# Patch embedding with image normalisation: pixel and tile loads interleaved, nine pixel pieces, totals of 80 images first, 20 early tokens

**Profiler page.** How to read it: one execution, slowest core, us unless ns; L and a number is a source line. 1 busy time by engine, 2 the same in 40 slices (tenths; PEclk the granted TensorE clock), 3 DMA queues, 4 the chain that set the end, 5 groups by cost and what they waited for, 6 DMA issues and landing times. The chain is left out here.

```text
span 914.1 us, 27036 instructions
## 1 busy us (share of the span) xinstructions
PE 816.5 (89%) x7876; PEld 751.3 (82%) x7889; DVE 727.9 (80%) x2874; ACT 600.5 (66%) x1378; POOL 581.3 (64%) x670
## 2 busy tenths in 40 slices
PE   3569999999699999999999999249999999999994
PEld 2569999999488888989889999238999999999983
DVE  5779999999678777777777778737888888888872
ACT  2658999999544444444444444038899898989982
POOL 3429999999204655666656557705666666687764
PEclk9779999999799999999999999669999999999997
DMA  9957988984414333322222222322332323233320
GB/s 357 426 204 271 327 305 286 332 292 172 146 32 127 98 87 93 89 77 68 68 73 74 70 70 59 98 56 64 86 88 83 90 76 86 76 90 85 90 71 5
DMA packets 74800, 122.20 MB, mean 134 GB/s; under 512 B 14845, under 2 KB 63359, under 8 KB 72026
## 3 DMA queue, kind: packets, MB, share of 16 engines
q1 hardware_dynamic: 60058, 98.06, 32.3%
q0 software_dynamic: 14080, 22.55, 8.2%
q10 hardware_dynamic: 576, 0.54, 0.2%
HBM read 85.77 MB, written 36.29 MB: 134 GB/s over the span
## 5 line engine op out<-in xcount | busy, mean ns | idle before, releaser
L807 POOL DMA_INDIRECT rows_by_expert<-attn_payload,attn_row_index x192 | 194.5, 1013 | 162.6 <-DVE attn_row_index L1060 108.4
L1406 POOL DMA_INDIRECT out<-ffn_out_rows,ffn_rows x184 | 201.6, 1096 | 108.0 <-DVE ffn_x_n L1467 64.9
L618 PE MATMUL bank<-tok_scaled_weights,tok_x_row 128*128 128x128 f32 x1216 | 144.8, 276 | 4.0 <-DVE tok_scaled_weights L539 3.5
L618 PEld LDWEIGHTS bank<-tok_scaled_weights,tok_x_row 128*128 128x128 f32 x1216 | 140.6, 192 | 7.4 <-DVE tok_scaled_weights L539 6.1
L1435 ACT ACTIVATE ffn_gelu<-bank,b_sb 128x256 f32<-128x256 f32 x368 | 143.8, 481 | 2.6 <-PE bank L1536 2.6
L406 POOL TENSOR_SCALAR tok_scaled_weights<-tok_w,tok_gamma 128x128 f32<-128x128 f32 x169 | 116.7, 700 | 23.1 <-PE bank L603 19.3
L1552 PE MATMUL bank<-w_hi,ffn_gelu_hi 128*128 x736 | 131.1, 219 | 0.0
L1484 DVE TENSOR_TENSOR ffn_gelu_lo<-ffn_gelu,ffn_gelu_hi 128x1024 f16<-128x1024 f32 x92 | 112.7, 1225 | 22.7 <-ACT ffn_gelu_hi L1446 20.6
L1554 PE MATMUL bank<-w_hi,ffn_gelu_lo 128*128 x736 | 130.3, 219 | 0.0
L1553 PE MATMUL bank<-w_lo,ffn_gelu_hi 128*128 x736 | 130.2, 219 | 0.0
L336 ACT ACTIVATE tok_scaled_weights<-tok_w,tok_gamma 128x128 f32<-128x128 f32 x355 | 115.6, 388 | 19.1 <-PE bank L603 8.9
(11 more groups left out here) (206 smaller groups left out, 1976.1 us busy)
## 6 DMA issues: line engine op xcount, KB each, us to landing
tok_x_row<-x_tiles SPq DMA_DIRECT2D x13, 3328.0 KB, 12.3
ffn_rows<-rows_by_expert SPq DMA_DIRECT2D x92, 132.0 KB, 2.2
hnT<-x_img SPq DMA_DIRECT2D x8, 1352.0 KB, 22.2
h_rows<-tok_h_row SPq DMA_DIRECT2D x13, 832.0 KB, 13.1
attn_h_in<-h_rows SPq DMA_DIRECT2D x64, 117.0 KB
attn_w_ffn_f<-w SPq DMA_DIRECT2D x8, 512.0 KB, 3.9
attn_h_in<-h_rows SPq DMA_DIRECT2D x128, 26.0 KB
rows_by_expert<-attn_payload,attn_row_index POOLq DMA_INDIRECT x192
```

The source lines that it names most:

```text
L618: last = nc.tensor.matmul(o, tile(t, k), wg[:, t % 4, k, :], start=False, stop=k == TILES_IN - 1 and i == n - 1)
L807: nc.gpsimd.indirect_dma_start(out=kept.by_expert[:, :], out_offset=bass.IndirectOffsetOnAxis(ap=idx[0:n, b % 4, 3 * j + k:3 * j + k + 1], ...
L1406: nc.gpsimd.indirect_dma_start(out=out[:, :], out_offset=bass.IndirectOffsetOnAxis(ap=pay[:, j % SLOT_UNROLL, k, D + 3:D + 4].bitcast(I32) ...
```

**Starting point.**

- median of 3 runs: 915.21 us (915.11 to 915.66)
- profiled execution: 916.01 us, its span 914.1 us
- busy, share of the span: PE 89%, PE weight load 82%, VectorE (DVE) 80%, ScalarE (ACT) 66%, GpSimd (POOL) 64%
- mean granted TensorE clock: 0.958
- DMA engines, mean over the span: 134 GB/s; 319 to 430 GB/s in each 10 us up to 50 us

**Reference program.**

```python
lu, ru, ld, rd = _shifts(x)                      # x: (128, 2, 104, 104)
concat = jnp.concatenate((x, lu, ru, ld, rd), axis=1)
mean = jnp.mean(concat, axis=(1, 2, 3), keepdims=True)
var = jnp.var(concat, axis=(1, 2, 3), keepdims=True)
normed = (concat - mean) * jax.lax.rsqrt(var + EPS)
normed = normed * gamma[None] + beta[None]
y = conv(normed, W, window_strides=(8, 8)) + b   # 13 x 13 = 169 tokens of 128 values
h = y
h = h + attention(layernorm(h), ...)
h = h + experts(layernorm(h), ...)
```

**Patch.** The first two tile rows are loaded in two parts each, of 7 and 6 tokens, with semaphores of their own for the first parts. The order of loads becomes: pixel pieces 0 to 3, 7 tokens of row 0, pieces 4 and 5, the other 6 tokens, pieces 6 to 8, row 1 in its two parts. The last piece of 16 images becomes two of 8. The first totals cover 80 images in place of 64, the second 48. Six groups (20 tokens) are early in place of five (17): five before the sums and one behind. The sums are multiplied by a column of 3/PIXELS, so that they give the mean and mean square at once, and the VectorE operations behind them are reordered.

```diff
-IMAGE_CHUNKS = 8
+CHUNK_AT = [0, 16, 32, 48, 64, 80, 96, 112, 120, IMAGES]
+IMAGE_CHUNKS = len(CHUNK_AT) - 1
...
+        FIRST_CHUNKS = 5
...
-        AHEAD = 5
+        AHEAD = 6
+        ROW_BEGINS = 7
...
+                def load_x(row, first=0, last=GRID):
+                    n, of_row = TILES_IN * IMAGES, row * GRID
+                    return sp.dma_start(x[:, row % 2, first * n:last * n],
+                                        x_dram[:, (of_row + first) * n:(of_row + last) * n])
...
-                load_x(0)
-                for c in range(4, IMAGE_CHUNKS):
+                load_x(0, 0, ROW_BEGINS).then_inc(s_xa[0], 16)
+                image_chunk(4)
+                image_chunk(5)
+                load_x(0, ROW_BEGINS).then_inc(s_x[0], 16)
+                for c in range(6, IMAGE_CHUNKS):
                     image_chunk(c)
-                load_x(1)
+                load_x(1, 0, ROW_BEGINS).then_inc(s_xa[1], 16)
+                load_x(1, ROW_BEGINS).then_inc(s_x[1], 16)
...
+                nc.gpsimd.memset(share5[:, :], 3.0 / PIXELS).then_inc(s_set, 1)
...
-                    b = slice(half * IMAGES // 2, (half + 1) * IMAGES // 2)
+                    chunks = [FIRST_CHUNKS, IMAGE_CHUNKS][half]
+                    b = slice(half * CHUNK_AT[FIRST_CHUNKS], CHUNK_AT[chunks])
...
-                    if c == IMAGE_CHUNKS // 2:
+                    if c == FIRST_CHUNKS:
                         totals(0)
...
-                then(nc.vector.tensor_scalar(s12[:, 0:1], sum_ps, 0.6 / PIXELS, None, ALU.mult))
-                nc.vector.tensor_scalar(s12[:, 2:3], ssq_ps, 0.6 / PIXELS, TOK_EPS, ALU.mult, ALU.add)
-                then(nc.vector.tensor_tensor(s12[:, 3:4], s12[:, 0:1], s12[:, 0:1], ALU.mult))
-                then(nc.vector.tensor_tensor(s12[:, 4:5], s12[:, 2:3], s12[:, 3:4], ALU.subtract))
-
-                then(nc.vector.tensor_scalar(s12[:, 5:6], s12[:, 4:5], TOK_EPS, None, ALU.max))
+                then(nc.vector.tensor_copy(s12[:, 0:1], sum_ps))
+                then(nc.vector.scalar_tensor_tensor(out=s12[:, 4:5], in0=s12[:, 0:1], scalar=s12[:, 0:1], in1=ssq_ps,
+                                                    op0=ALU.mult, op1=ALU.subtract))
+
+                nc.vector.tensor_scalar(sv[:, 0:1], s12[:, 0:1], -1.0, None, ALU.mult)
+                then(nc.vector.tensor_scalar(s12[:, 6:7], s12[:, 4:5], -1.0, TOK_EPS, ALU.mult, ALU.add))
+                then(nc.vector.tensor_scalar(s12[:, 5:6], s12[:, 6:7], TOK_EPS, None, ALU.max))
                 dve.wait_ge(s_pow, 1)
-                nc.vector.tensor_scalar(sv[:, 0:1], s12[:, 0:1], -1.0, None, ALU.mult)
...
-                    if at == 0:
+                    if j < 2 and at + n <= ROW_BEGINS:
+                        pe.wait_ge(s_xa[j], 16)
+                    elif at == 0 or j < 2:
                         pe.wait_ge(s_x[j % 2], 16 * (j // 2 + 1))
...
-                for q in range(GROUPS):
+                for q in range(AHEAD - 1):
                     early_products(q)
                 pe.wait_ge(s_sums, 4)
-                five = kept.col(C_MULT + 4)
-                nc.tensor.matmul(sum_ps, sums[:, 0, :], five, start=True, stop=True)
-                nc.tensor.matmul(ssq_ps, sums[:, 1, :], five, start=True, stop=True).then_inc(s_sum_ps, 1)
-                for q in range(GROUPS, AHEAD):
-                    early_products(q)
+                pe.wait_ge(s_set, SET)
+                nc.tensor.matmul(sum_ps, sums[:, 0, :], share5[:, :], start=True, stop=True)
+                nc.tensor.matmul(ssq_ps, sums[:, 1, :], share5[:, :], start=True, stop=True).then_inc(s_sum_ps, 1)
+                early_products(AHEAD - 1)
```

More of the change, by code:

```diff
@@ L155, in tokens @@
         EDGE = TOKENS - INNER
-        PER_CHUNK = IMAGES // IMAGE_CHUNKS
+        FIRST_CHUNKS = 5
         x_img = hnT[:, :].rearrange("p (b t) -> p b t", t=TOKENS)
@@ L192, in tokens @@
         mhalf = sb("minus_half", [128, 4])
+        share5 = sb("five_of_all_pixels", [128, 1])
         eps = sb("eps", [128, 4])
@@ L203, in tokens @@
         s_x, s_gb = ([sem(f"{n}{i}") for i in range(2)] for n in ("x_row_loaded", "parts_row_loaded"))
+        s_xa = [sem(f"x_row{i}_begun") for i in range(2)]
         s_set, s_idb = sem("constants_set"), sem("ident_cast")
@@ L213, in tokens, with images @@
         s_hn, s_tp, s_hnT = sem("hn_ready"), sem("hn_transposed"), sem("hnT_written")
-        SET = 4
+        SET = 5
+        def images(c):
+            return slice(CHUNK_AT[c], CHUNK_AT[c + 1])
         T_AT, T_N = [0, 128], [128, TOKENS - 128]
         ALL_GROUPS = GROUPS * GRID
-        AHEAD = 5
+        AHEAD = 6
+        ROW_BEGINS = 7
         def group(q):
@@ L249, in image_chunk @@
                 def image_chunk(c):
[L250 to L255, removed]
+                    at = slice(CHUNK_AT[c] * TOKENS, CHUNK_AT[c + 1] * TOKENS)
+                    sp.dma_start(hnT[:, at], x_img_dram[:, at]).then_inc(s_img[c], 16)
+                def load_x(row, first=0, last=GRID):
+                    n, of_row = TILES_IN * IMAGES, row * GRID
+                    return sp.dma_start(x[:, row % 2, first * n:last * n],
+                                        x_dram[:, (of_row + first) * n:(of_row + last) * n])
                 def load_parts(row):
@@ L300, in _ @@
                     if row + 1 < GRID:
-                        load_x(row + 1)
+                        load_x(row + 1).then_inc(s_x[(row + 1) % 2], 16)
                         if row == 1:
@@ L315, in square_edges @@
                 def square_edges(c):
-                    b = slice(c * PER_CHUNK, (c + 1) * PER_CHUNK)
+                    b = images(c)
                     act.wait_ge(s_img[c], 16)
@@ L443, in image_moments @@
                     dve.wait_ge(s_img[c], 16)
-                    for b in range(c * PER_CHUNK, (c + 1) * PER_CHUNK):
+                    for b in range(CHUNK_AT[c], CHUNK_AT[c + 1]):
                         nc.vector.bn_stats(bn[:, b, :], x_img[:, b, 0:INNER])
-                    b = slice(c * PER_CHUNK, (c + 1) * PER_CHUNK)
+                    b = images(c)
                     nc.vector.tensor_reduce(edge[:, 0, b], x_img[:, b, INNER:], AX.X, ALU.add).then_inc(s_bn16, 1)
                 def edge_squares(c):
-                    b = slice(c * PER_CHUNK, (c + 1) * PER_CHUNK)
+                    b = images(c)
                     dve.wait_ge(s_sq, c + 1)
@@ L460, in totals @@
                     done = 3 * half
-                    dve.wait_ge(s_bn16, IMAGE_CHUNKS // 2 * (half + 1))
-                    dve.wait_ge(s_red, IMAGE_CHUNKS // 2 * (half + 1))
+                    dve.wait_ge(s_bn16, chunks)
+                    dve.wait_ge(s_red, chunks)
                     nc.vector.tensor_tensor(t0, even, odd, ALU.add)
```

**After the run.** Slower: a run takes 1.6% more time than it did.

The changed kernel takes 930.6 us (929.67 to 931.28, 4 runs) against 915.16 us (914.65 to 915.66): ratio 1.0163, 95% interval 1.0151 to 1.0175, so it is slower by 15.4 us. The profiled execution has a span of 929.4 us.

A forecast was written before the change was run, and what follows sets the result against it. The stretch up to 65 us was taken as bounded by a chain from pixel loads to the first bias matmul. 1.5 + 3.3 - 2 to 2.5 gave 2.3 to 2.8 us won: 912.7 us, range 909.8 to 915.0.

The forecast's parts named there:

- 20 tokens are done in place of 17, worth some 3.3 us of PE: Start of the token stage: three more tokens done early save PE some 3.3 us, at 1.1 us each.
- The later stages: Everything behind the start: claimed to be unchanged, so the 2.3 to 2.8 us won stays.
- The fifth pixel piece 4 us earlier, totals near 52: VectorE's image moments: with seven tokens loaded first, the fifth piece lands about 4 us earlier; totals end near 52 us.
- The sums some 3 us earlier: PE's summing matmuls: start some 3 us earlier than 56.22, behind early token 16, which lasts until about 53.3.
- Token 16: Early token on PE before the sums, its weights made last by ScalarE: keeps PE until about 53.3 us.
- The transpose near 58: PE's transpose behind the sums: near 58 us against 63.81, as only three tokens follow the sums, at full clock.
- PE comes to the sums at full clock: PE before the sums: arrives without a gap, at full clock, where three to four early tokens ran at half clock before.
- The bias waits for the parts and starts near 63.3: First bias matmul: parts' loads, issued at 61.23, take 2 us to land; start near 63.3 against 64.84, 1.5 us won.
- The clock drops in that wait and takes back up to 2 us: PE before the bias: waits about 5 us, clock probably drops, next tokens at half speed give back up to 2 us.
- The strongest way to a slower kernel: SyncE's queue: extra transfers hold the parts' stores back; parts 4 us later, PE cold, about 916.8 us; slower 0.05.

**Why the prediction was wrong.**

The forecast was 912.7 us, with 909.8 to 915.0; the changed kernel took 930.6.

**The main cause, which the forecast didn't see.** The change raises the early groups, those that PE multiplies before ScalarE empties the first bank, from five to six while there are six banks to accumulate them in. This distance stays for the rest of the stage. From then on PE can't begin a group until ScalarE has emptied the very next bank in turn, and ScalarE does that only behind scaling the weights of the group that PE wants to begin; the last of these weights wait for PE in turn, as they take the place of those of the token four before. The engines, overlapped before, now partly take turns: each group of PE begins 0.05 to 0.10 us after ScalarE has emptied a bank, and a token costs 1.190 us in place of 1.078 over the remaining 149. It was shown from four sides: setting the early groups back to five in the changed kernel gives 915.59 us; setting them to six in the kernel before gives 932.84; taking one bank away from the kernel before, with its five early groups, gives 930.31; and keeping six of each but letting ScalarE empty the bank before it scales gives 911.15. The last of these shows more than this cause: the same order with five early groups also quickens a token from 1.083 to 1.057 us, against 1.190 to 1.058 with six.

**The step that failed** is "20 tokens are done in place of 17, worth some 3.3 us of PE". The early tokens were taken as work moved forward and nothing else, and the pace of all tokens behind them as unchanged. (The later stages did stay as they were: the token stage ends 15.1 us late, the first expert rows are loaded 15.1 us late, and the kernel takes 15.4 us more.) In the changed kernel the last token matmul came 13.7 us later: 16.8 us more by the slower pace, less 3.2 us for the three tokens. Even with the bank emptied first they were worth little: 911.15 us with six early groups against 911.65 with five, overlapping intervals. Part of their worth goes at the end of the stage, where VectorE has one group more left when PE is done: from the last token matmul to VectorE's last statistics it took 9.0 to 9.1 us in the four kernels with six early groups and 7.5 to 7.6 in the four with five. The code held the answer: PE's `products(q)` waits for group q - 6 to be emptied, ScalarE's step k scales the weights of group `AHEAD + k` and then empties group k, and with `AHEAD = 6` these are the two ends of one wait. The Trainium skill, page Perfetto Trace Analysis, section Optimization Strategy, says that the same gap repeating for a stretch on the engine that should be saturated can mean too few buffers for the next tile. The trace agrees: from 80 to 215 us PE stood idle for 0.97 us in front of each of the nine groups of four tokens, and its weight loads had 26 shorter waits for ScalarE's emptying, 6.9 us in sum.

**The fifth pixel piece 4 us earlier, totals near 52** held: VectorE began it at 29.69 against 33.74 and ended the totals at 52.26 against 56.17.

**The sums some 3 us earlier** was off: they started at 55.12, 1.1 us earlier. Token 16 was taken to end near 53.3, but the early tokens ran later: PE stood idle for 4.60 us up to 42.62, because ScalarE makes the weights of token 8 behind the squares of the seventh pixel piece, and that piece lands no sooner than before (the squares start at 40.86 against 40.28); then two tokens ran at about half speed. The stretch 40 to 50 us has a granted clock of 0.66, against 1.00 before.

**The transpose near 58** came out at 59.7, in place of 63.8. That PE comes to the sums at full clock held: 1.00 granted from 55 to 60 us against 0.50.

**The bias waits for the parts and starts near 63.3** held: 63.48, after 3.48 us of waiting (about 5 had been taken), and 1.95 us after the first of their loads was issued (2 had been taken). With the stores of the parts issued earlier it started at 61.35 and waited for VectorE instead.

**The clock drops in that wait and takes back up to 2 us** held: 0.66 granted from 60 to 70 us, a mean of half and full clock, against 0.91 before. The Trainium skill, page TensorE: Matmul & The Clock Gate, Part 1, says that the array falls to half rate when idle and is released by activity; these numbers agree, as PE had waited 3.48 us in this stretch and 0.66 us before. The first 24 token matmuls took 3.89 us where they took 2.87 before. From the first bias matmul to the first token matmul it took 2.40 us, against 1.34 in the kernel before with six early groups, where PE had waited 0.43 us: some 2.1 us in all. With five early groups this ate the rest of the gain from the start, so that everything else in the change is worth nothing that can be measured (915.59 against 914.98 us).

**The strongest way to a slower kernel** that was named, with slower at a chance of 0.05 in all: stores held back further by more queued transfers. It didn't happen: their issue ended at 59.0 against 58.8, and the loads of the parts were issued at 61.53 against 61.23.

**What to carry to other kernels.**

Before a prefetch or lead is lengthened, count the buffers that it rotates through. Where, as here, the engine that empties a buffer first does work for the item that wants it, keep the lead at least one below their number, or let that engine empty the buffer first. A change in a prologue is not priced by the prologue alone; the same constant sets the distance in every later step, and 0.11 us in each of 149 steps outweighs all that is won at the start. A longer lead also leaves more work behind at the end: 1.5 us of it here for one group more. And where one engine both frees a resource and prepares the next item, try freeing first: that order alone took the changed kernel, with five early groups, from 915.59 to 911.65 us.

**What the runs showed of the hardware that was not expected.**

The profile put the waits of PE in front of the four-token groups down to "issue" (8.7 us in 9 waits from 80 to 215 us), although each of them ended 0.10 us after ScalarE's emptying, and they vanished when that was moved forward.

A wait of PE in front of the first bias matmul cost time behind it too. In the changed kernel, after 3.48 us of waiting, the first 24 token matmuls took 3.89 us, with 0.66 granted from 60 to 70 us. With five early groups and the bank emptied first it was 4.48 us after 6.12 us, again at 0.66. With six, the bank emptied first and the parts stored earlier it was 2.92 us after 0.65 us, at 1.00. The length of the wait alone doesn't set the price: in the changed kernel with five early groups it was 3.70 us after 4.29 us, at 0.83.
